# DRAM layout of token blocks by column tiles, 32-row transfers of residual and result, block stores first, two buffers for token sums

## The edit

The arrays `xq_dram` and `xs_dram` are laid out as [partition, column tile, k, 128] instead of [partition, k, 512]. The transfers of one column tile so have runs of 2 KB instead of 512 B; the loads of a whole block into `xc_raw` become four transfers, one for each k, with runs of 512 B. `x_cols` and VectorE's transpose into it follow that order. Residual loads and result stores of blocks 0 to 2 become four transfers of 32 rows. In SyncE's list of an attention tile the block stores come ahead of the weight transfers, and the stores of the token sums come one tile later. GpSimd does two of the four token sums after the residual sum of the tile and the other two in the next tile. Odd column tiles use `tt` as their buffer. Both pairs of weight sums are therefore loaded back from `wgt_dram`, pair 0 after S1's load. `x1n` is used with one place during attention. Counts of semaphores follow (16 becomes 64 where one transfer became four); they are left out below.

```diff
-    x_cols = at("x_cols", 176, [KC, P // SQ, TPB, SQ])
+    x_cols = at("x_cols", 176, [2, P // SQ, KH, TPB, SQ])
-    xq_dram = nc.dram_tensor("xq_dram", [PASSES, 2, 2, P, KH, BLOCK], F32)
-    xs_dram = nc.dram_tensor("xs_dram", [4, P, KH, BLOCK], F32)
+    xq_dram = nc.dram_tensor("xq_dram", [PASSES, 2, 2, P, TPB, KH, P], F32)
+    xs_dram = nc.dram_tensor("xs_dram", [4, P, TPB, KH, P], F32)
+    def first_part(i, n):
+        if i % 2:
+            return tt[:, n, :].rearrange("p (k t) -> p k t", k=KH)
+        return (first_a1, first_a2)[n // 2][:, n % 2, :, :]
...
+            def load_sums(p):
+                sp.dma_start(tt[:], wgt_dram[:, p, :, :].rearrange("q p n -> p q n")).then_inc(t01_loaded, 16)
...
-                        sp.dma_start(xq_dram[b // 2, b % 2, g, :, :, cols(a)].rearrange(
-                                         "(b j) k n -> j k b n", j=SQ),
-                                     x_cols[a * SQ:(a + 1) * SQ, KH * g:KH * g + KH, :, :, :].rearrange(
-                                         "j k b u i -> j k b (u i)")).then_inc(xq_stored, 16)
+                        sp.dma_start(xq_dram[b // 2, b % 2, g, :, a, :, :].rearrange("(b j) k n -> j b (k n)", j=SQ),
+                                     x_cols[a * SQ:(a + 1) * SQ, g, :, :, :, :].rearrange(
+                                         "j b k u i -> j b (k u i)")).then_inc(xq_stored, 16)
+            def load_columns(slot, part):
+                for k in range(KH):
+                    sp.dma_start(xc_raw[slot][:, k, :].rearrange("p (a n) -> p a n", a=TPB),
+                                 part[:, :, k, :]).then_inc(xc_loaded[slot], 16)
             def load_xc(P_, slot, block, g):
-                sp.dma_start(xc_raw[slot][:], xq_dram[P_, block, g]).then_inc(xc_loaded[slot], 16)
+                load_columns(slot, xq_dram[P_, block, g])
...
             def load_first(i):
-                sp.wait_ge(xq_stored, 256)
-                if i > 0:
-                    sp.wait_ge(xs_stored, 64 * i)
+                if i == 0:
+                    sp.wait_ge(xq_stored, 256)
+                elif i == 1:
+                    sp.wait_ge(wgt_stored, 48)
+                else:
+                    sp.wait_ge(xs_stored, 64 * (i - 1))
...
             for t in range(2, TILES):
                 if SUMS <= t < SUMS + TPB:
                     load_first(t - SUMS)
+                if t >= 6 and t % TPB == 2:
+                    store_cols(t // TPB - 1)
+                if SUMS < t < SUMS + TPB:
+                    store_first_sums(t - SUMS - 1)
                 if t == TILES - 1:
                     sp.wait_ge(q_low, TILES)
                     load_xc(0, A11, 0, 0)
+                    store_first_sums(TPB - 1)
...
                     load_first_sum(S1)
+                    load_sums(0)
                     load_first_sum(S3)
                     load_first_sum(S2)
-                if t >= 6 and t % TPB == 2:
-                    store_cols(t // TPB - 1)
-                if SUMS <= t < SUMS + TPB:
-                    store_first_sums(t - SUMS)
                 store_x1(t - 2)
...
             def load_res(P_, T, i, place):
-                sp.dma_start(res[:, place, :], column_rows(x1_dram, 2 * P_ + T, i)).then_inc(res_loaded[place], 16)
+                for u in range(TPB):
+                    sp.dma_start(res[u * SQ:(u + 1) * SQ, place, :],
+                                 x1_dram[column_rows(2 * P_ + T, i, u), :]).then_inc(res_loaded[place], 16)
             def store_out(P_, T, i):
                 sp.wait_ge(y_summed, 8 * P_ + 4 * T + i + 1)
...
+                for u in range(TPB):
+                    sp.dma_start(out[column_rows(2 * P_ + T, i, u), :].rearrange("p (h n) -> p h n", h=HALF),
+                                 y_all[u * SQ:(u + 1) * SQ, 2 * T:2 * T + 2, i, :]).then_inc(out_stored, 16)
...
             def attend(t):
                 if t == TILES - 1:
+                    more_first_sums(TPB - 1)
                     for n in range(POOL_LOWS):
                         pool_low(n)
...
+                if SUMS < t < SUMS + TPB:
+                    more_first_sums(t - SUMS - 1)
+                rstd(norm_a, t - 2, 0)
+                sum_x1(t - 2)
                 if SUMS <= t < SUMS + TPB:
                     first_sums(t - SUMS)
-                rstd(norm_a, t - 2, 0)
-                sum_x1(t - 2)
...
-                    elif p == 1:
-                        act.wait_ge(t1_loaded, 16)
+                    elif p < 2:
+                        act.wait_ge(t01_loaded, 16 * p + 16)
...
-                dve.transpose(x_cols[:, :, :, u % TPB, :].rearrange("p k b i -> p (k b) i"),
-                              x1n[:, u % 2, :].rearrange("p (m i) -> p m i", i=SQ)).then_inc(cols_ready, 1)
+                dve.transpose(x_cols[:, :, :, :, u % TPB, :].rearrange("p g b k i -> p g k b i"),
+                              x1n[:, 0, :].rearrange("p (g k b i) -> p g k b i", g=2, k=KH, i=SQ)
+                              ).then_inc(cols_ready, 1)
```

More of the change, by code:

```diff
@@ L550, in store_late @@
                     sp.wait_ge(xq_stored, 32 * (LNT + i))
-                sp.dma_start(xq_dram[1, 1, g, :, :, cols(i)], tile).then_inc(xq_stored, 16)
+                sp.dma_start(xq_dram[1, 1, g, :, i, :, :], tile).then_inc(xq_stored, 16)
+            def load_columns(slot, part):
+                for k in range(KH):
+                    sp.dma_start(xc_raw[slot][:, k, :].rearrange("p (a n) -> p a n", a=TPB),
+                                 part[:, :, k, :]).then_inc(xc_loaded[slot], 16)
             def load_xc(P_, slot, block, g):
-                sp.dma_start(xc_raw[slot][:], xq_dram[P_, block, g]).then_inc(xc_loaded[slot], 16)
+                load_columns(slot, xq_dram[P_, block, g])
             def load_first_sum(slot):
-                sp.dma_start(xc_raw[slot][:], xs_dram[(S1, S2, S3, S4).index(slot)]).then_inc(xc_loaded[slot], 16)
+                load_columns(slot, xs_dram[(S1, S2, S3, S4).index(slot)])
             def load_first(i):
-                sp.wait_ge(xq_stored, 256)
-                if i > 0:
-                    sp.wait_ge(xs_stored, 64 * i)
-                for block, tile in enumerate((first_a1, first_a2)):
-                    for g in range(2):
-                        sp.dma_start(tile[:, g, :, :], xq_dram[0, block, g, :, :, cols(i)]).then_inc(xp_loaded, 16)
+                if i == 0:
[4 more added lines that the diff above has]
+                    sp.wait_ge(xs_stored, 64 * (i - 1))
+                for n in range(4):
+                    sp.dma_start(first_part(i, n), xq_dram[0, n // 2, n % 2, :, i, :, :]).then_inc(xp_loaded[i % 2], 16)
             def store_first_sums(i):
                 sp.wait_ge(xs_done, 4 * i + 4)
-                for j, part in enumerate((first_a2[:, 1], first_a1[:, 0], first_a2[:, 0], first_a1[:, 1])):
-                    sp.dma_start(xs_dram[j, :, :, cols(i)], part).then_inc(xs_stored, 16)
+                for j, n in enumerate((3, 0, 2, 1)):
+                    sp.dma_start(xs_dram[j, :, i, :, :], first_part(i, n)).then_inc(xs_stored, 16)
             load_residual(0)
@@ L669, in row_block, with column_rows @@
                 return slice(block * BLOCK + i * P, block * BLOCK + (i + 1) * P)
[L671 to L675, removed]
+            def column_rows(block, i, u):
+                return slice(block * BLOCK + u * P + i * SQ, block * BLOCK + u * P + (i + 1) * SQ)
             def load_late(i):
@@ L885, in first_sums, with more_first_sums @@
                 pool.tensor_tensor(a21, a11, a21, ALU.subtract).then_inc(xs_done, 1)
+            def more_first_sums(i):
+                a11, a12, a22 = first_part(i, 0), first_part(i, 1), first_part(i, 3)
                 pool.wait_ge(xs_done, 4 * i + 2)
@@ L919, in sum_s3 @@
                 if h == 0:
[L920 to L921 removed]
+                    pool.wait_ge(xc_loaded[S3], 128)
+                    pool.wait_ge(xc_loaded[S2], 128)
                 pool.tensor_tensor(piece(xc_raw[S3], h), piece(xc_raw[S3], h), piece(xc_raw[S2], h),
@@ L985, in _ @@
             clear_rest(0)
+            pool.wait_ge(xs_stored, 64 * TPB)
             pair_sums(2, between=TILES - 2)
@@ L1543, in sum_s1 @@
                 if h == 0:
-                    dve.wait_ge(xc_loaded[S2], 32)
-                    dve.wait_ge(xc_loaded[A22], 32)
+                    dve.wait_ge(xc_loaded[S2], 128)
+                    dve.wait_ge(xc_loaded[A22], 128)
                 dve.tensor_tensor(piece(xc_raw[S1], h), piece(xc_raw[S2], h), piece(xc_raw[A22], h),
@@ L1563, in x1_norm @@
                 if g == 3:
-                    if u > 1:
-                        dve.wait_ge(cols_ready, u - 1)
+                    if u > 0:
+                        dve.wait_ge(cols_ready, u)
                     dve.wait_ge(norm_l.rstd_done, u + 1)
-                    dve.tensor_scalar(x1n[:, u % 2, :], x1_of(u), norm_l.moments[:, 0, 0:1], norm_l.rstd[:, 0:1],
```

(1 more changed line is left out.)

29 lines of the change are left out of this document (12 added, 17 removed).

## What the kernel has to compute

```
x = x + layernorm(attention(layernorm(x)))     # one head: q, k, v of width 256, softmax over 2048, Wo 256 x 1024
x = x + layernorm((silu(h @ Wg.T) * (h @ Wu.T)) @ Wd.T)   # h = layernorm(x); Wg, Wu: 2752 x 1024, Wd: 1024 x 2752
```

## Where the time went without the edit

| | |
|---|---|
| median of 3 runs | 1746.72 us (1746.01 to 1748.37) |
| profiled execution | 1745.5 us, of which span 1743.7 us |
| TensorE busy | 1653.9 us, 95% |
| VectorE, ScalarE, GpSimd busy | 64%, 36%, 28% |
| mean granted clock of TensorE | 0.979 |
| all DMA | 319.21 MB, mean 183 GB/s |

### One profiled run, no edit

How to read it: one execution, slowest core, us unless ns; L and a number is a source line. 1 busy time by engine, 2 the same in 40 slices (tenths; PEclk the granted TensorE clock), 3 DMA queues, 4 the chain that set the end, 5 groups by cost and what they waited for, 6 DMA issues and landing times.

```text
span 1743.7 us, 20699 instructions
## 1 busy us (share of the span) xinstructions
PE 1653.9 (95%) x7576; PEld 1370.5 (79%) x7576; DVE 1113.3 (64%) x1637; ACT 623.6 (36%) x1125; POOL 481.0 (28%) x409
## 2 busy tenths in 40 slices
PE   7999999899999999999997899689999999996997
PEld 6888887777888888888886787468888888885886
DVE  7864888777765666666563867345655555643666
ACT  3323343336323333333363543222232332343551
POOL 3231554443354434543110104211211111200003
PEclk9999999999999999999999999889999999998999
DMA  7552565767454554545795664444444544576772
GB/s 280 193 191 87 193 210 173 219 187 269 166 180 150 193 183 167 163 139 166 257 338 164 191 198 155 157 148 143 135 141 148 174 136 141 182 251 193 227 238 97
DMA packets 165651, 319.21 MB, mean 183 GB/s; under 512 B 12848, under 2 KB 45744, under 8 KB 162608
## 3 DMA queue, kind: packets, MB, share of 16 engines
q1 hardware_dynamic: 165552, 317.91, 55.1%
HBM read 214.30 MB, written 103.56 MB: 182 GB/s over the span
## 4 chain that ended last, share of the span: by engine, by line
PE 82%; DMA 7%; DVE 5%; SPq 2%; issue 2%; POOL 2%; ACT 0%; DVEq 0%; POOLq 0%; ACTq 0%
PE ps L347 25%; PE ps L349 25%; PE ps L348 25%; DMA w_raw<-hsp_dram 3%; PE ps L1964 2%; PE ps L1860 1%; PE ps L1909 1%; DMA first_a<-xq_dram 1%; PE ps L1965 1%; SPq L542 1%; DMA out<-y_all 1%; PE ps L1910 1%; SPq L565 1%; DMA xs_dram<-first_a 1%; DVE y_all L1780 1%
## 5 line engine op out<-in xcount | busy, mean ns | idle before, releaser
L1323 DVE TENSOR_TENSOR slots<-w_raw,slots 128x512 fp32r<-128x512 f32 x500 | 402.8, 827 | 322.1 <-ACT slots L1132 321.9
L347 PE MATMUL ps<-xc,slots 128*128 128x512 f32 x1208 | 473.1, 392 | 26.1 <-issue 15.5
L1132 ACT CAST slots<-w_raw 128x512 fp32r<-128x512 f32 x504 | 301.4, 621 | 511.1 <-PE ps L349 466.4
L348 PE MATMUL ps<-xc,slots 128*128 128x512 f32 x1208 | 471.8, 391 | 0.0
L349 PE MATMUL ps<-xc,slots 128*128 128x512 f32 x1208 | 471.6, 390 | 0.0
L347 PEld LDWEIGHTS ps<-xc,slots 128*128 128x128 f32 x1208 | 227.8, 189 | 74.4 <-issue 16.4
L349 PEld LDWEIGHTS ps<-xc,slots 128*128 128x128 f32 x1208 | 227.8, 189 | 47.7
L348 PEld LDWEIGHTS ps<-xc,slots 128*128 128x128 f32 x1208 | 227.9, 189 | 47.2
L347 PE MATMUL ps<-slots 128*128 128x512 f32 x572 | 224.3, 392 | 28.9 <-DVE slots L1323 28.9
L348 PE MATMUL ps<-slots 128*128 128x512 f32 x572 | 223.6, 391 | 0.0
L349 PE MATMUL ps<-slots 128*128 128x512 f32 x572 | 223.5, 391 | 0.0
(11 more groups left out here) (184 smaller groups left out, 2359.2 us busy)
## 6 DMA issues: line engine op xcount, KB each, us to landing
w_raw<-hsp_dram SPq DMA_DIRECT2D x154, 256.0 KB, 4.0
hsp_dram<-hs SPq DMA_DIRECT2D x20, 1792.0 KB, 8.3
w_raw<-wffn SPq DMA_DIRECT2D x134, 256.0 KB, 3.6
w_raw<-wffn SPq DMA_DIRECT2D x58, 512.0 KB, 6.1
w_raw<-wdt_dram SPq DMA_DIRECT2D x88, 256.0 KB, 3.9
wgt_dram<-tt SPq DMA_DIRECT2D x21, 1024.0 KB, 8.3
w_raw<-wgt_dram SPq DMA_DIRECT2D x84, 256.0 KB, 2.8
xc_raw<-xq_dram SPq DMA_DIRECT2D x9, 1024.0 KB, 6.0
```

Source lines behind the costliest of these rows:

```text
L347: pe.matmul(dst, stat(HIGH), mov(HIGH), start=first, stop=False, skip_group_check=reread)
L348: pe.matmul(dst, stat(HIGH), mov(LOW), start=False, stop=False, skip_group_check=reread)
L1132: act.copy(operand(n, HIGH), source(n)).then_inc(w_high, 1)
L1323: return dve.tensor_tensor(dst, src, high.bitcast(F32), ALU.subtract)
```

## Measured

Change in run time: -3.5%.

The changed kernel takes 1684.12 us (median of five, 1683.81 to 1687.24) against 1746.72 (1745.63 to 1748.37): ratio 0.9645, 95% interval 0.9631 to 0.9659. Forecast were 1675 and 1660 to 1702.

What follows compares the result with a forecast made beforehand. TensorE was taken as the bound. From the profiled span of 1743.7, -64 - 3 - 17 + 2 + 10.2 gave 1671.9; with 1.8 us around it and 1.2 for the median, 1675 us, range 1660 to 1702.

Steps and rivals of the forecast that it cites:

- Feed-forward part, -64: Residual loads and result stores in 32 rows: all four TensorE stalls go, -64 us (bounds 0 and -64).
- The margin of 4 to 5 us: Residual blocks: the next operand lands near 942, plus 1.4 us of work, before TensorE runs dry at 948.
- the port rule: 32 neighbouring partitions reach 8 of 16 ports, halving each 32-row transfer's rate; operand near 945 to 947, sum unchanged.
- rival 2: Half a gain in the feed-forward part: slower 32-row transfers make operands late, 19 us, so 1694; chance 0.17.
- rival 4: SyncE becomes the bound: stalls return above 0.77 us per 32-row issue, up to 1770 us; chance 0.04.
- Tail, -3: End of the span: the last result store no longer queues behind draining four-engine stores, -3 us (bounds 0 and -4).
- Layout and transpose, 0: DRAM layout by column tiles, 0 (bounds 0 and +4); VectorE's block transpose at the same price, 0 (+15 if doubled).
- Attention order, -17: Attention tiles: new order of work and second buffer bring a tile back to 15.92 us, -17 us (bounds -17 and 0).
- The two new waits, +12.2: End of attention: two new ScalarE waits that hold up TensorE, priced at +2 and +10.2 us.
- (a): Tile 15: ScalarE waits for all sum stores before its weight casts, +2 us (bounds 0 and +4).
- (b): End of attention: ScalarE's cast waits for pair 0's weight sums from DRAM, +8 us and +2.2 for low clock.

Runs made afterwards that it cites:

- `b_rows32`: The kernel before with only the residual loads and result stores of blocks 0 to 2 as four transfers of 32 rows; 1680.57 us, ratio 0.9626.
- `c_four`: The changed kernel with the old four-row form of residual loads and result stores put back; 1750.5 us, ratio 1.0020.
- `b_wide`: The kernel before with these residual and result rows in plain order, one transfer of 128 rows each (token pairing left out); 1678.39 us, ratio 0.9613.
- `b_two`: The kernel before with each of these transfers cut into two of 2 x 32 rows; 1867.03 us, ratio 1.0692.
- `a_wait_late`: The changed kernel with ScalarE's wait for the sum stores moved from before its first four casts to before those of operands 4 to 6; 1676.81 us.
- `a_both`: The changed kernel with ScalarE's sum-store wait moved later and pair 0's weight sums loaded ahead of SyncE's wait for the last weighing; 1672.81 us.

## Afterwards

### Why the prediction was right

The sign and most of the size come from the 32-row transfers, by the mechanism stated: with an outer dimension of 4 these transfers had a quarter of the engines' time. `b_rows32`, `c_four`, `b_wide` and `b_two` show it from four sides. The measured 1684 lies 9 us above the 1675, at the edge of the forecast's own range of 1667 to 1685, and nearly all of that is one term, the last below. Step by step:

- *Feed-forward part, -64.* Measured -61.4. The margin of 4 to 5 us at the residual blocks shrank: the operand was cast 14.3 us after the first residual, where 11.3 and a cast were expected. That is the time that the prediction gave for the port rule of the Trainium skill ("SBUF — State Buffer", on the DMA port swizzle), 14 to 16 us, and the rate per engine, 0.6 of that of wide transfers, is near the half that goes with it. The agreement in time is weak support: the prediction shows no working for its 945 to 947, and twice the 9.1 us of `last_res` would have given 951. And the share rose to 0.48 and 0.65, and another order of the parts changed nothing, so the rule's mechanism is neither shown nor excluded. The later operands cost two waits of 0.6 and 1.5 us: rival 2 was true in kind and a ninth of its size, since what TensorE had in stock covered the rest. SyncE's issues took 8.50 / 16 = 0.53 us in the block, below the 0.77 of rival 4.
- *Tail, -3.* Measured -4.9, beyond the bound of -4: the last stores landed 2.0 us (median) after their issue, where the 3.2 us of stores elsewhere were taken.
- *Layout and transpose, 0.* The block transpose stayed at 1.25 us; no wait of TensorE for `xc` appears in the down steps.
- *Attention order, -17.* Measured -17.5: the tiles from 6 to 14 take 15.8 to 16.0 us each, the last step 15.5. The first exponentials of the kernel before show where the 17 us were, as the prediction said: 14.8 between tiles 11 and 15 (23.6, 17.3, 18.2 and 19.4 us for a tile) and 2.5 between tiles 7 and 8. GpSimd's wait for the token parts, this row of the view of before, is gone from that of after:

```profile
POOL first_a L883 <- DMA first_a<-xq_dram: 24.8, 4, 9.7
```

  SyncE's eight block stores of tile 6 now hold it 7.11 us, not 10.14; in the trace after:

```profile
246.92 7.11 SPq L551 DMA_DIRECT2D xq_dram<-x_cols  x8
```

- *The two new waits, +12.2.* Measured +21.2. This is the term that was mis-sized, and by its first half. For (a), ScalarE was expected to go on 5.4 us after its first exponential; it went on 9.6 us after (396.75 - 387.17), of which it waited 6.80 for the sum stores. Three things make up the 4.2 us. The stores were to be issued from 0.5 us into the tile, but went out from 389.10, 1.9 us into it: GpSimd ended at 388.65, and in SyncE's written order the four loads of A11 stand ahead of these stores and held it until 389.05, which the prediction left out. The four issues took 2.65 us instead of 1.7. And the landing took 5.0 us instead of 3.2, a row from a quieter stretch, while here the stores share the engines with 1 MB of A11 at a share of 1.00 (385 to 395). ScalarE so went on 6.9 us later than before, where 2.7 was assumed, against a slack of 1.0; TensorE stood 5.1 us, and the clock fell. That delayed the last weighing, and with it SyncE's issue of S1: 23.3 us after the first exponential (410.51) instead of 15.4 (418.95 - 403.52). For (b), `tt` took 8.8 us where 7.1 was the term; TensorE's wait was 10.0 us for 8, and ScalarE's 16.1 for about 11. In sum (a) cost 7.9 us up to that issue instead of 2, and (b), by difference, some 13 with its clock instead of 10.2. The two waits were priced each by itself against the unshifted kernel; the second began where the first ended. `a_wait_late` gives the first price again: 7.3 to 8.3 us.

The last experiments add what the prediction did not see: behind both waits lies one more limit. Once `tt` is loaded early the DMA engines are full from 385 to 420 (shares of 0.98 to 1.15 in `a_both`), and each wait that is removed uncovers the next transfer that ScalarE meets in its list (`tt`, then S1, then S3), with TensorE behind it at `o_half` or at the copy `e_first`. Of the 21.2 us, 14.4 came back by moving waits and transfers.

### What to carry to other kernels

Look at the DMA share where one kind of transfer is alone: where it stands at 4/16 or 2/16, look for an outer dimension of 4 or 2 in the access pattern. Here making those transfers plain was worth 66 to 68 us, in four pieces or in one, and halving them without doing so cost 120. Price a landing by a row from a stretch that is as full as the one in question, and look up what stands ahead of the transfer in the issuing engine's order. Where a chain of waits ends in time without a releaser, compare the end of every candidate with the start of the waiting engine before you name one. Where two waits follow one another on an in-order engine, work out the second from the first's delayed end, and expect that removing either uncovers what was queued behind it.

### What the runs showed of the hardware

A transfer with an outer dimension of 4 runs at a share of 0.26 and 100 GB/s, one with 2 at 0.13 and 51 GB/s, which is 385 and 392 GB/s at a share of 1. Plain transfers of 128 rows keep that rate (187 at 0.49). Transfers of 32 rows, 128 KB each, come to 111 GB/s at 0.48, and to 105 at 0.45 with their partitions in another order; I had not expected a busy engine to move only 0.6 as much. A load of 1 MB (`tt`) could be cast 8.8 us after its issue in the changed kernel (share 0.94 to 1.00 from 415 on) and 9.6 us after it in `a_both` (1.05 to 1.15); the fastest of the kernel before landed in 7.1. A VectorE subtraction of 0.69 us took 2.90 beside a GpSimd add of 2.73.
